# Graph network in one kernel: four fixed sums a group in attention, adding passes with extra blocks interleaved and four tile buffers

**Profiler page.** The page is one execution under the profiler, slowest core; times in us unless marked ns, Lnnn a source line. Parts: engine busy times, 40 slices in busy tenths (PEclk is TensorE's granted clock), DMA queues, the critical chain, the costliest instruction groups (busy, mean ns, idle before and its releaser), DMA issues. The chain is left out here.

```text
span 6606.6 us, 125122 instructions
## 1 busy us (share of the span) xinstructions
PE 4862.1 (74%) x29741; PEld 3331.4 (50%) x29742; DVE 4409.6 (67%) x11346; ACT 2979.6 (45%) x5701; POOL 3027.1 (46%) x3014
## 2 busy tenths in 40 slices
PE   5757746878887556676666766666666779989988
PEld 2322315666666545555555555555555534444545
DVE  9989977878886567777777557888887632231121
ACT  2834824777776225666665433555555300000000
POOL 2744734777776006666666204777777110000000
PEclk9989977999999778999999878999999899999999
DMA  2000002334345115544444303555556135545578
GB/s 64 0 3 1 0 22 80 117 115 118 118 117 102 39 46 148 146 143 145 144 145 144 60 21 108 152 152 153 153 152 139 43 123 188 183 158 188 178 245 292
DMA packets 476557, 767.42 MB, mean 116 GB/s; under 512 B 127646, under 2 KB 370782, under 8 KB 476412
## 3 DMA queue, kind: packets, MB, share of 16 engines
q1 hardware_dynamic: 352812, 491.57, 22.8%
q0 software_dynamic: 121344, 273.06, 16.4%
q10 hardware_dynamic: 2256, 0.89, 0.1%
HBM read 543.10 MB, written 220.82 MB: 116 GB/s over the span
## 5 line engine op out<-in xcount | busy, mean ns | idle before, releaser
L778 POOL DMA_INDIRECT ACC<-tab_kv,STAGE x1664 | 1655.2, 995 | 1330.4 <-DMA STAGE<-LISTS 687.9
L1352 ACT ACTIVATE PS<-PS,X 128x512 f32<-128x512 f32 x1456 | 963.5, 662 | 178.3 <-PE PS L1013 95.6
L1013 PE MATMUL PS<-ITEM 128*128 128x512 f16 x1456 | 569.6, 391 | 580.8 <-ACT PS L1352 576.1
L778 POOL DMA_INDIRECT SCR<-tab_h,STAGE x832 | 802.9, 965 | 316.3 <-issue 205.4
L976 PE MATMUL PS<-Q,SCR 128*128 x4992 | 703.9, 285 | 105.8 <-issue 101.0
L976 PEld LDWEIGHTS PS<-Q,SCR 128*128 128x128 f32 x4992 | 644.2, 195 | 214.5 <-issue 201.3
L737 POOL DMA_INDIRECT placed<-ACC,X x464 | 498.0, 1073 | 393.2 <-DVE X L1622 241.5
L1174 PE MATMUL PS<-ACC,Q 128*64 128x512 f16 (+3 forms) x3185 | 581.6, 371 | 30.4 <-POOLq L297 15.5
L1910 DVE TENSOR_TENSOR ACC<-ACC,PS 128x548 f32 x416 | 302.0, 726 | 417.8 <-PE PS L995 416.2
L865 PE MATMUL PS<-Q 128*128 128x416 f16 x2304 | 458.0, 342 | 159.9 <-DVE Q L1658 159.5
L1357 ACT ACTIVATE X<-PS 128x512 f16<-128x512 f32 x936 | 555.4, 593 | 6.8 <-DMA adj<-X 6.8
(11 more groups left out here) (375 smaller groups left out, 9133.8 us busy)
## 6 DMA issues: line engine op xcount, KB each, us to landing
ACC<-adj SPq DMA_DIRECT2D x273, 896.0 KB, 4.6
adj<-X SPq DMA_DIRECT2D x936, 128.0 KB
adj<-ITEM SPq DMA_DIRECT2D x520, 128.0 KB
ACC<-tab_kv,STAGE POOLq DMA_INDIRECT x1664
SCR<-tab_h,STAGE POOLq DMA_INDIRECT x832
tab_kv<-SCR SPq DMA_DIRECT2D x14, 896.0 KB, 4.1
placed<-ACC,X POOLq DMA_INDIRECT x464, 2.3
adj<-ZERO SPq DMA_DIRECT2D x1, 6272.0 KB, 27.6
```

The costliest lines, as they stand in the source:

```text
L778: nc.gpsimd.indirect_dma_start(G[:, q, j, 0:w], None, table, bass.IndirectOffsetOnAxis(STAGE[:, u, q * S4 + j:q * S4 + j + 1], 0))\
L1013: nc.tensor.matmul(CLASS_SUM[k % 2], OHS1[:, k % ring, :], OHD[:, k % ring, :], start=False, stop=True, skip_group_check=True).then_inc(ad ...
L1352: nc.scalar.activation(CLASS_SUM[(k + 1) % 2], CLASS_SUM[k % 2], ACT.Copy, scale=KEEP[:, bass.ds(i, 1)])\
```

**Timings so far.**

| what | value |
| --- | --- |
| median of 3 runs | 6605.76 us (6601.22 to 6609.31) |
| the profiled execution's own time | 6608.68 us |
| its span in the profile | 6606.6 us |
| mean granted TensorE clock | 0.934 of full speed |
| busy: PE 4862.1, PEld 3331.4, DVE 4409.6, ACT 2979.6, POOL 3027.1 us | 74%, 50%, 67%, 45%, 46% |
| DMA | 767.42 MB, mean 116 GB/s |

**Computes.**

```python
def reference(x, src, dst, ...):
    edge_index = jnp.stack([src, dst])              # 100000 edges, 6250 nodes, 128 features
    h = jnp.maximum(_layernorm(x, axis=-1), 0.0)
    x = x + _L0_gnn_ref(h, edge_index, ...)         # messages from |h[dst] - h[src]|, mean over edges
    h = jnp.maximum(_layernorm(x, axis=-1), 0.0)
    x = x + _L1_gnn_ref(h, edge_index, ...)         # two layers of graph attention, 8 heads
    h = jnp.maximum(_layernorm(x, axis=-1), 0.0)
    x = x + _L2_gnn_ref(h, src, dst, ...)           # graph convolution
    h = jnp.maximum(_layernorm(x, axis=-1), 0.0)
    x = x + _L3_gnn_ref(h, edge_index, ...)         # two graph convolutions and a dense layer
    return x

# in one attention layer
att = jnp.einsum('ehd,ehd->eh', q[dst], k[src]) / scale
att = jnp.nan_to_num(jnp.clip(att, -50.0, 50.0), ...)
m = jax.ops.segment_max(att, dst, num_segments=n)
ex = jnp.exp(att - m[dst])
s = jax.ops.segment_sum(ex, dst, num_segments=n)
alpha = ex / (s[dst] + 1e-16)
msg = (v[src] * alpha[:, :, None]).reshape(-1, D)
aggr = jax.ops.segment_sum(msg, dst, num_segments=n)

# in one graph convolution (the others scale in the same manner)
agg = jax.ops.segment_sum(h[src], dst, num_segments=n)
out = (agg * jax.lax.rsqrt(deg_in)[:, None]) @ weight + bias
```

**Modification.** In attention the slots, the base tile, the clears and the single addition go. Each step's sums go to a fixed quarter of two banks, and VectorE adds the four one by one at the places of their tiles, as in the pass of differences: one after the reduction, one after a one-hot, two after the messages. In the adding passes TensorE no longer stops for all engines after the dense layer; it starts a block of the first group when its rows are there. From block 26 of the first group on, the extra blocks are interleaved with the group's own blocks. The last steps of one convolution run between the first blocks of the next, whose rows are waited for four tiles at a time. The tile chunks have four buffers instead of three, loaded in the new order, and a part of `EXT` is cleared earlier.

```diff
         XG = ACC[:, NT * L1W + TG * D:NT * L1W + 2 * TG * D].rearrange("p (t d) -> p t d", t=TG)
+        EXT_LATE = NT * L1W + 2 * TG * D - 3 * QJ * W4 // 2
         HS = tmp(5).rearrange("p (t d) -> p t d", t=TG)
 
         def fourth(i):
             return SCR[:, i * W4:(i + 1) * W4]
         ROWT, SCALED, LIFTED, MIXED, NORMED, NORMT = (fourth(i) for i in range(6))
         NODES = [SCR[:, (6 + i) * W4:(7 + i) * W4] for i in range(2)]
-        TILES3 = [ACC[:, i * QJ * W4 // 2:(i + 1) * QJ * W4 // 2].bitcast(F16).rearrange("p (j w) -> p j w", j=QJ) for i in range(3)]
+        tile_homes = [ACC[:, i * QJ * W4 // 2:(i + 1) * QJ * W4 // 2] for i in range(3)] + [LISTS[:, NT * D // 2:NT * D // 2 + QJ * W4 // 2]]
+        TILES4 = [home.bitcast(F16).rearrange("p (j w) -> p j w", j=QJ) for home in tile_homes]
         EXT = ACC[:, 3 * QJ * W4 // 2:3 * QJ * W4 // 2 + NW * W4]
         IDENT16 = ITEM[:, 0:P // 2].bitcast(BF16)
...
@@ -296,6 +296,11 @@
             n = phase[key] = phase.get(key, 0) + 1
             eng.drain().then_inc(phase_done, 1)
             eng.wait_ge(phase_done, ENGINES * n)
+
+        def leave_phase(eng, key):
+
+            phase[key] = phase.get(key, 0) + 1
+            eng.drain().then_inc(phase_done, 1)
 
         def end_dense(eng):
...
-        tiles_in, tiles_used = [sem(f"tiles_loaded{i}") for i in range(3)], sem("tiles_used")
+        tiles_in, tiles_used = [sem(f"tiles_loaded{i}") for i in range(4)], sem("tiles_used")
...
 
-        def sums_at(j):
-
-            return (j * 512, j * 512 + D) if j < 3 else (AW, 1024 + AW)
+        def sums_at(kind, j):
+
+            if kind == "diff":
+                return (j * 512, j * 512 + D) if j < 3 else (AW, 1024 + AW)
+            return j * 256, None
 
         def items_of(name, it, u):
...
-
-        def group_slots(eng, gi):
-
-            return values(eng, SLOTS_OF[:, bass.ds(gi * S4, S4)], 0, S4 - 1)
-
-        def group_base(eng, gi):
-
-            return values(eng, BASES[:, bass.ds(gi, 1)], 0, NT - S4)[0]
 
...
+        first_turn, extra = [], 0
+        for t in range(NT):
+            first_turn.append((0, t))
+            while t >= EXTRA_FROM and extra * (NT - EXTRA_FROM) < NT * (t + 1 - EXTRA_FROM):
+                first_turn.append((1, extra))
+                extra += 1
+        assert extra == NT
+        chunk_order = list(dict.fromkeys((place, t // QJ) for place, t in first_turn))
+        chunk_order += [(place, q) for place in range(2, NW + 1) for q in range(NQ)]
+
         def chunk(k, place, q):
 
-            return (k * (NW + 1) + place) * NQ + q
+            return k * len(chunk_order) + chunk_order.index((place, q))
 
...
-            k, place, q = m // ((NW + 1) * NQ), m // NQ % (NW + 1), m % NQ
+            k, (place, q) = m // len(chunk_order), chunk_order[m % len(chunk_order)]
...
+        def sum_bank(k, g):
+
+            return banks[(g + k) % 2]
 
...
-                sp.dma_start(TILES3[m % 3][:, :, 0:w], adj[g][:, q * QJ:(q + 1) * QJ, 0:w]).then_inc(tiles_in[m % 3], 16)
+                sp.dma_start(TILES4[m % 4][:, :, 0:w], adj[g][:, q * QJ:(q + 1) * QJ, 0:w]).then_inc(tiles_in[m % 4], 16)
...
-                    for q in range(3):
-                        tiles(0, 0, q)
+                    for place, q in chunk_order[0:4]:
+                        tiles(0, place, q)
                 end_phase(sp, "sp")
                 if l == 0:
                     load_e(1)
             for k, n in enumerate(CONVS):
-                for place in range(NW + 1):
-                    for q in range(NQ):
-                        m = chunk(k, place, q)
-                        if m >= 3:
-                            chunk_free(sp, m - 3)
-                            tiles(k, place, q)
+                for place, q in chunk_order:
+                    m = chunk(k, place, q)
+                    if m >= 4:
+                        chunk_free(sp, m - 4)
+                        tiles(k, place, q)
...
                 if l == 1:
+                    nc.gpsimd.memset(EXT[:, EXT_LATE:], 0.0)
                     split_rows()
                 end_phase(pool, "pool")
-            nc.gpsimd.memset(EXT, 0.0).then_inc(ext_zero, 1)
+            nc.gpsimd.memset(EXT[:, 0:EXT_LATE], 0.0).then_inc(ext_zero, 1)
...
-                    if kind == "att":
-                        slots = group_slots(pe, gi)
-                        wait(pe, s, "acc", gi)
-                        for k in range(2):
-                            nc.tensor.matmul(SUMS[:, k * 512:(k + 1) * 512], NIL16[:, 0:P], IOTA512[:, :],
-                                             start=True, stop=True)
-                        for j in range(S4):
-                            ins = nc.tensor.matmul(SUMS[:, bass.ds(slots[j] * 256, w)], OH[:, u % 4, j, :], M[:, u % 2, j, :],
-                                                   start=False, stop=True, skip_group_check=True)
-                        ins.then_inc(s["agg"], 1)
-                        return
                     wait(pe, s, "acc", gi * S4)
                     for j in range(S4):
                         oh = OH[:, u % 4, j, :]
-                        at, more = sums_at(j)
+                        at, more = sums_at(kind, j)
                         dst = SUMS[:, at:at + w]
-                        nc.tensor.matmul(dst, oh, G[:, u, j, 0:w], start=True, stop=True)
-                        ins = nc.tensor.matmul(SUMS[:, more:more + D + 1], oh, M[:, u % 2, j, 0:D + 1],
-                                               start=True, stop=True)
+                        if kind == "att":
+                            ins = nc.tensor.matmul(dst, oh, M[:, u % 2, j, :], start=True, stop=True)
+                        else:
+                            ins = nc.tensor.matmul(dst, oh, G[:, u, j, 0:w], start=True, stop=True)
+                        if kind == "diff":
+                            ins = nc.tensor.matmul(SUMS[:, more:more + D + 1], oh, M[:, u % 2, j, 0:D + 1],
+                                                   start=True, stop=True)
                     ins.then_inc(s["agg"], 1)
...
                     turn(g)
                 turn(NG - 1, last=True)
-                end_phase(pe, "pe")
-
-            def stream(k, w, loops, between, halves=1):
+                if l == 0:
+                    end_phase(pe, "pe")
+                else:
+                    leave_phase(pe, "pe")
+
+            def stream(k, w, loops, between, rows_ready, tail, halves=1):
 
                 s, rows = cv[list(CONVS)[k]], parts3(k, w)
                 last = len(rows) - 1
 
-                def add(g, q):
+                def block(g, t):
+                    q, j = t // QJ, t % QJ
                     m = chunk(k, group_place(g), q)
-                    pe.wait_ge(tiles_in[m % 3], 16 * (m // 3 + 1))
-                    for j in range(QJ):
-                        t = q * QJ + j
-                        half = t % halves * w
-                        for i, part in enumerate(rows):
-                            ins = nc.tensor.matmul(banks[g % 2][half:half + w, 0:width(g)], part[:, t, :],
-                                                   TILES3[m % 3][:, j, 0:width(g)], start=t < halves and i == 0,
-                                                   stop=i == last and t >= NT - halves and
-                                                   not (loops and t % halves < len(tiles_of(g))))
-                    ins.then_inc(tiles_used, 1)
-
-                def extras(q):
+                    if j == 0:
+                        pe.wait_ge(tiles_in[m % 4], 16 * (m // 4 + 1))
+                    half = t % halves * w
+                    for i, part in enumerate(rows):
+                        ins = nc.tensor.matmul(sum_bank(k, g)[half:half + w, 0:width(g)], part[:, t, :],
+                                               TILES4[m % 4][:, j, 0:width(g)], start=t < halves and i == 0,
+                                               stop=i == last and t >= NT - halves and
+                                               not (loops and t % halves < len(tiles_of(g))))
+                    if j == QJ - 1:
+                        ins.then_inc(tiles_used, 1)
+
+                def extra_block(e, tile):
+                    q, j = e // QJ, e % QJ
                     m = chunk(k, 1, q)
-                    pe.wait_ge(tiles_in[m % 3], 16 * (m // 3 + 1))
-                    ts = values(pe, EXT_TILE[:, q * QJ:(q + 1) * QJ], 0, NT - 1)
-                    for j in range(QJ):
-                        b = k * NT + q * QJ + j
-                        if q * QJ + j >= 2:
-                            pe.wait_ge(ext_added, b - 1)
-                        for i, part in enumerate(PARTS[k]):
-                            ins = nc.tensor.matmul(EXTRA_SUM[k][(q * QJ + j) % 2][0:w, :], part[:, bass.ds(ts[j] * w, w)],
-                                                   TILES3[m % 3][:, j, :], start=i == 0, stop=i == last)
```

(158 more changed lines are left out.)

**Estimate beforehand.** The prediction took GpSimd's gathers, 5.0 us a group, to bound attention and the exchange with VectorE to limit the adding passes' extra blocks; 95 us plus 100 us made 195 us, so 6410 us, from 6330 to 6480.

**Outcome.** Run time went down by 3.0%.

The changed kernel takes 6406.4 us (6406.06 to 6414.39) against 6606.56 us before: a ratio of 0.9701, 95% interval 0.9684 to 0.9718. The spans of the two profiles are 6412.1 and 6606.6 us. Their difference of 194.5 us lies in these stretches; an attention pass is taken from its first to its last reduction of scores on VectorE, an adding pass from its first own matmul to that of the next pass, or to the end.

What follows compares the result with a forecast made beforehand.

Steps and rivals of the forecast that it cites:

- 95 us in the attention passes: First attention pass: 208 groups fall from 5.8 to 5.35 us each, 0.45 x 208, about 95 us; nothing from the second.
- 100 us in the adding passes: Three adding passes: 54 us for extra blocks, 15.5 us at the start, 10 us twice between passes, 12 us for tiles.
- the mechanism in attention: Attention groups: TensorE's fetch (0.63 us), clears (0.60 us) and most of VectorE's 0.95 us wait leave the loop.
- GpSimd's gathers set the floor: Attention passes: four gathers take 5.0 us a group; the second pass is already there, the first falls to 5.35 us.
- The 1.0 us for four additions: VectorE in an attention group: four narrower additions estimated at 1.0 us together, in place of one of 0.73 us.
- Interleaving the extra blocks: Adding passes: 147 extra blocks take 50 us against 30 us of matmuls; mixing them in returns 18 us three times, 54 us.
- The fourth buffer: Adding passes: waits for tiles, 36.4 us on both queues, fall by half, some 12 us of time.
- The start wait: Start of the adding passes: a wait of 15.5 us (31.1 counts weight load and matmul) mostly vanishes.
- The two handovers: The two later changes from one adding pass to the next, taken at 10 us each.
- The lower clock: Attention groups: idler TensorE clocks lower, sums take twice as long, 6.2 us a group, adding 320 us, near 6820; slower 0.04.

**Why the prediction's total was right while several of its steps were not.**

The prediction was 6410 us, and the changed kernel takes 6406.4 us. It was put together from 95 us in the attention passes and 100 us in the adding passes. With the attention part of the change alone the kernel took 6478.0 us: 127 us come from attention (118 us by the passes themselves) and 72 us from the adding passes. So the mechanism in attention was right and its size too small, the adding passes were put too high, and that the two errors cancel to 4 us is luck.

**The main cause.** In attention, a loop ran from VectorE's messages over TensorE's fetch, clears and sums to VectorE's addition, and VectorE waited in it: 406.2 us in the two passes, 38.7 us after the change. The change shortens the loop on TensorE (no fetch, no clears). It also has VectorE do two additions of the group before ahead of the sums, so that it comes to its next addition 0.73 us later and needs only 0.29 us for it. Either of the two is nearly enough, as the sums of the two passes show:

| attention passes with | both passes, us |
| --- | --- |
| fetch, clears and one wide addition (before) | 2306.3 |
| no fetch, no clears, four spread additions (changed) | 2188.6 |
| fetch, clears, four spread additions | 2193.5 |
| no fetch, no clears, one wide addition | 2213.3 |
| no fetch, no clears, four additions in one place | 2302.0 |
| fetch, clears, four additions in one place | 2897.5 |

Their gains do not add up, since what both remove is the same wait. The four narrow additions are no gain by themselves: in one place they took the first pass to 1229.5 us even with the short loop.

**That GpSimd's gathers set the floor**, about 5.0 us a group, held: 5.35 us a group for the first pass met 5.39 us (1116.7 us over 207 periods), and the second pass, where nothing was expected, lost 11.8 us of 1083.7 us. That the first pass stays above the floor was put down to the clock; in the trace VectorE holds GpSimd there for 35.9 us, up to 2.0 us at a time. The second pass takes 1071 to 1073 us in four kernels whose TensorE and VectorE do different work in it (changed; its attention part alone; with fetch and clears; with the additions in one place), and the gathers there follow one another almost without a pause. With the old wide addition and no fetch and clears, VectorE waited 203.1 us for gathers in that pass. What the prediction left out is that VectorE's own work has come nearly as high: with a quarter of the gathers left out the passes fell by 16 us each only, and GpSimd waited for VectorE, 5.1 us a group. The 1.0 us for four additions was a fair estimate (VectorE's busy time rose by 0.30 us a group over the 0.73 us of the single one), but the issue gaps of 120.5 us and the small gaps between the additions were not in it, and VectorE's whole work was never set against the gathers' 5.0 us. The Trainium skill (Perfetto Trace Analysis, Identifying the Most-Contended Engine) says to take the engine with the highest occupancy as the bottleneck. The trace agrees only in part: VectorE is busy 930 of 1072 us in the second pass and GpSimd 804 us, but with the 0.3 us before each gather GpSimd's pace is as long.

**Interleaving the extra blocks** was put at 54 us and is worth 21 us: with the blocks behind the first group again the kernel took 6427.3 us, and its passes were 15 us longer by the trace. The prediction took away most of the 20 us by which the extra blocks of a pass exceeded the matmuls' 30 us, as if VectorE's exchange made them. The trace of the kernel before puts most of the idle time ahead of these blocks down to issue, and most of that stays (three passes; before, then after):

```profile
  issue: 95.6, 127
  DVE ACC L2169: 29.2, 40
...
  issue: 69.6, 119
  DVE ACC L2205: 15.2, 24
  DMA ACC<-adj: 11.2, 6
  DMA LISTS<-adj: 2.0, 1
```

The wait for VectorE is halved, and waits for tiles have come in. In the first group of the first pass the blocks span 57.6 us with 23 own blocks among them.

**The fourth buffer** was put at 12 us and is worth 67 us in the new order: with three buffers the kernel took 6473.5 us, and TensorE idles 89.1 us before own blocks, against 8.1 us. This is the largest miss. The prediction read the tile waits of the kernel before, 36.4 us, as the most there was to gain. In the steady part of the last pass, where nothing is interleaved, four buffers raise the stream from 299 to 328 GB/s. Some 43 of the 89.1 us stand in the three first groups, where an own chunk keeps its buffer while extra chunks pass through the others and fewer buffers are left for loading ahead; that reading was not tested alone. The 67 us and the 21 us are each what one edit is worth with all others in place, and do not add up to the 72 us.

**The start wait** of 15.5 us went as forecast: the stretch ahead of the first adding pass is 14.5 us shorter. The two handovers, put at 10 us each, gave about 6.5 and 0.6 us: from the last own matmul of one pass to the first of the next it was 8.6 and 3.2 us before and 2.1 and 2.6 us after. The second gap, 3.2 us, was smaller than the 10 us that it was to give back.

**The lower clock**, that TensorE, left idle longer, would be granted less and so make the kernel slower, came in part: 0.91 instead of 0.99 in the second pass. It cost little, as the gathers and VectorE set the pace there: with fetch and clears put back the clock was 0.98 and the pass took 1070.6 us, against 1071.9 us. In the attention passes 0.83 was seen only with fetch, clears and four additions in one place.

**What to carry to other kernels.**

A wait between two engines can be removed by shortening the one engine's part or by giving the other something to do in it; price the two together, for the second one often finds the wait already gone. After the wait is gone, sum up the next engine's whole work, fetches into registers and waits between its own instructions included, and hold it against every other pace; two paces that lie close hide one another, and speeding up one of them alone gives little. When a stream of tiles is made denser, a buffer more may be worth more than all the waits for tiles that the old trace shows.

**What the runs showed of the hardware that was not expected.**

Two additions of 128 x 137, each waiting for the semaphore of the one before, took 0.73 us and four took 1.61 us, a start every 0.44 us, while one alone takes 0.29 us. In the pass of differences of the kernel before, two additions of 128 x 128 and 128 x 129 with no such wait between them start 0.20 us apart:

```profile
1604.55 0.29 DVE L1895 TENSOR_TENSOR ACC<-ACC,PS 128x128 f32 x1
1604.75 0.28 DVE L1897 TENSOR_TENSOR ACC<-ACC,PS 128x129 f32 x1
```

The Trainium skill (VectorE: DVE Perf Modes, The DRAIN you can't avoid) states that a semaphore after each of a row of copies costs nothing extra. This trace does not agree for an instruction that waits for the one before it: the difference is 0.24 us, and the measurement decides here, though no run took the wait alone away.

The products on VectorE, ahead of which the four tile numbers are fetched, show issue gaps of up to 0.8 us before them, 120.5 us in the two passes. The fetch alone does not make them: with the four additions in one place VectorE fetches the same numbers, and no such gap stands before the products. They show where two additions that wait for one another stand between the messages and the fetch; why is not shown.
